# Eight-core transformer block: instruction orders, filler matmuls and the first unit's row maxima are changed

**Trace summary.** One profiled execution on the slowest core, in us unless ns is written; L12 is line 12 of the kernel. 1 busy time (PEld: TensorE's weight loads), 2 busy tenths in 40 slices (PEclk: granted clock), 3 DMA queues, 4 the chain that ended last, 5 costly groups with the idle time before them and its releaser, 6 DMA issues.

```text
span 224.1 us, 3927 instructions; the slowest of 8 cores (220.3 to 224.1 us)
## 1 busy us (share of the span) xinstructions
PE 194.3 (87%) x1364; PEld 138.7 (62%) x1364; DVE 164.7 (73%) x450; ACT 111.2 (50%) x232; POOL 38.5 (17%) x43
## 2 busy tenths in 40 slices
PE   1867599997789999979989999999999999977754
PEld 0755475476556766646767777666867777845531
DVE  4697930369995996386899997624788779999773
ACT  3456458730688228665652345845542432542341
POOL 7427844670000000020000100000000010110100
PEclk9999755566799999999999999999999999999996
DMA  6999999469320002260100000001000000000001
GB/s 121 278 306 315 234 228 236 135 136 271 116 72 3 0 0 79 53 136 8 44 0 1 0 9 0 1 3 28 21 0 3 1 0 4 0 0 23 3 23 47
DMA packets 10139, 16.46 MB, mean 73 GB/s; under 512 B 2024, under 2 KB 7560, under 8 KB 9864
## 3 DMA queue, kind: packets, MB, share of 16 engines
q1 hardware_dynamic: 8856, 14.64, 23.8%
q10 hardware_dynamic: 1264, 1.57, 3.0%
HBM read 12.44 MB, written 2.88 MB: 68 GB/s over the span
## 4 chain that ended last, share of the span: by engine, by line
PE 49%; DVE 28%; issue 8%; DMA 5%; SPq 5%; ACT 3%; POOL 1%; POOLq 0%; ACTq 0%; DVEq 0%
PE GU L1281 14%; DVE mneg L861 9%; PE Y L1301 8%; PE OD L1232 7%; SPq L523 4%; DVE taken L893 3%; PE S L1208 3%; DMA proj<-in_w_proj 2%; PE GU L1289 2%; DVE work L954 2%; PE GU L1313 2%; DMA taken<-od_sb 2%; PE Y L1130 2%; PE S L1244 1%; DVE work L938 1%
## 5 line engine op out<-in xcount | busy, mean ns | idle before, releaser
L1281 PE MATMUL GU<-wgu_h,yT_split 128*128 128x512 f32 (+1 forms) x144 | 52.8, 416 | 0.3
L1301 PE MATMUL Y<-wd,work 128*128 128x256 f32 x136 | 35.1, 384 | 0.1
L861 DVE TENSOR_REDUCE mneg<-S 128x4 f32<-128x1024 f32 x27 | 32.2, 1219 | 2.0 <-PE S L1178 1.7
L644 ACT ACTIVATE E<-S 128x1024 f32<-128x1024 f32 x30 | 29.7, 1025 | 7.8 <-PE S L1208 4.8
L1281 PEld LDWEIGHTS GU<-wgu_h,yT_split 128*128 128x128 f32 x144 | 27.4, 194 | 9.7 <-issue 2.4
L1281 PE MATMUL GU<-wgu_l,yT_split 128*128 128x512 f32 (+1 forms) x72 | 28.0, 389 | 0.0
L1301 PEld LDWEIGHTS Y<-wd,work 128*128 128x128 f32 x136 | 23.9, 190 | 4.1 <-issue 0.8
L681 ACT ACTIVATE work<-GU 128x256 f32<-128x256 f32 (+1 forms) x36 | 13.4, 373 | 23.9 <-PE GU L1281 23.9
L938 DVE SCALAR_TENSOR_TENSOR work<-work,GU 128x256 f32<-128x256 f32 (+1 forms) x36 | 14.5, 402 | 12.6 <-ACT work L681 12.4
L690 ACT COPY work<-GU 128x256 f32<-128x256 f32 (+1 forms) x36 | 13.0, 361 | 21.5 <-PE GU L1289 21.2
L568 POOL TENSOR_TENSOR wgu_l<-late,wgu_h 128x1024 fp32r<-128x1024 f32 (+1 forms) x9 | 20.0, 2243 | 9.8 <-ACT wgu_h L604 9.7
(11 more groups left out here) (206 smaller groups left out, 328.5 us busy)
## 6 DMA issues: line engine op xcount, KB each, us to landing
late<-in_w_gu SPq DMA_DIRECT2D x8, 512.0 KB, 7.0
wd<-in_w_d SPq DMA_DIRECT2D x1, 2176.0 KB, 13.0
aug<-rows SPq DMA_DIRECT2D x8, 192.0 KB
late<-in_w SPq DMA_DIRECT2D x1, 1408.0 KB, 8.0
rows<-xs SPq DMA_DIRECT2D x4, 256.0 KB, 5.2
aug<-rows ACTq DMA_DIRECT2D x4, 192.0 KB
taken<-od_sb SPq DMA_DIRECT2D x24, 32.0 KB, 1.9
late<-in_w SPq DMA_DIRECT2D x1, 640.0 KB, 5.8
```

The costliest lines, as they stand in the source:

```text
L644: act.activation(E[m % 2][:, g0:g0 + 2, :, :].rearrange("p a b c -> p a (b c)"), score_buffer(u, "X", k)[:, :, :], ACT.Exp, scale=float(DH ...
L861: dve.tensor_reduce(dst, score_buffer(u, "H", k)[:, :, :].rearrange("p v (c l) -> p v c l", c=2), AX.X, ALU.max, negate=True).then_inc(s1_ ...
L1281: ins = pe.matmul(GU[m % 2][:, 0:width], b[:, c, :], a[:, at:at + width], start=(i == 0), stop=(i == len(parts) - 1))
L1301: ins = pe.matmul(Y[:, 0:L], hT[m % 3][:, i * P:(i + 1) * P], wd[:, e, :], start=(e == 0), stop=(e == NX - 1))
```

**Old kernel.**

- median of 3 runs: 226.36 us (225.79 to 226.53)
- profiled execution, its own time: 226.05 us
- its span, slowest core (all: 220.3 to 224.1): 224.1 us
- TensorE busy: 194.3 us (87%)
- VectorE busy: 164.7 us (73%)
- ScalarE busy: 111.2 us (50%)
- GpSimd busy: 38.5 us (17%)
- mean granted TensorE clock, core 0: 0.922

**Computes.**

```python
x = x + L0_xattn(_layernorm(x), ctx, ctx, gamma)      # 8 heads over the feature axis, softmax over 256
x = x + L0_ffn(_layernorm(x), ...)                    # router: 4 of 16 SwiGLU experts, and one shared expert
x = x + L1_xattn(_layernorm(x), ctx, ctx, Wq, Wk, Wv, Wo)
x = x + L1_ffn(_layernorm(x), w1, w2, w3)             # rmsnorm, int8-like activations, ternary weights

def L0_xattn(q, k, v, gamma):                         # (B, 64, 256), dq = 8
    qk = jnp.einsum('bhdq,bhdl->bhql', qh, kh) * scale
    sm = jax.nn.softmax(qk, axis=-1)
    return gamma * jnp.einsum('bhql,bhdl->bhdq', sm, vh)

def L0_ffn(x, ...):                                   # H = 256, I = 128, E = 16
    scores = jax.nn.sigmoid(x @ gate_w.T)
    _, topk_idx = lax.top_k(scores + expert_bias, 4)
    topk_w = scores[topk_idx] / sum(scores[topk_idx])
    for each expert e:                                # all are computed, weights of the unchosen are zero
        acc += cw[:, e] * (silu(x @ wg.T) * (x @ wu.T) @ wd.T)
    return acc + shared_expert(x)

def L1_ffn(x, w1, w2, w3):                            # H = 704
    return bitlinear(silu(bitlinear(x, w1)) * bitlinear(x, w2), w3)
```

**Patch.** The lists of SP, GpSimd (POOL), ScalarE (ACT), VectorE (DVE) and TensorE (PE) are permuted; no operation of the computation is added or dropped. On TensorE the number of filler matmuls (W) of unit 0 goes from 24 to 26, and they stand elsewhere; the 14 of unit 3, behind the last expert, are gone. In the first unit the reduces of the row maxima write their results into the first 32 columns of the PSUM tensor `OD` instead of `mneg`, and the two operations that split them read them there. `0D24` and `0D25` of TensorE come to stand behind the last expert together, and of VectorE's work between `3J0` and `3D0` some is exchanged. In the diff, the lists of POOL and ACT and the first part of DVE's are cut out.

```diff
@@ -48,49 +48,48 @@
 RING = True
 ORDER = {
     "SP": """
-    0N0 0N1 1N1 2N0 0L2 1N0 0L0 0L1 0I1 0L3 2N1 0L9 0L4 3N0 0L6 0L5 0L7 0L8 2A2 2A3 0I0 3N1 2P0 0L10 0L11 1M0
-    3A2 2M0 3A3 1G0 3P0 2G0 3M0 3G0 0D25 1D25 2D25 3D25
+    0N0 0N1 0L3 1N0 0L0 2N0 1N1 0I1 0L2 0I0 0L1 2N1 0L4 3N0 0L5 0L6 3N1 0L8 2A2 0L7 2A3 2P0 0L10 0L11 1M0 0L9
+    2M0 1G0 3A2 3A3 3P0 2G0 3M0 3G0 0D25 1D25 2D25 3D25
     """,
...
     "DVE": """
...
-    1E4 0C10 1Y4 1E5 2R1 3H4 1Y5 3H5 0D0 1E6 0D3 1Y6 3H6 3H7 1E7 0D4 1Y7 0D5 0D9 0D6 2R2 0D7 0D8 3M0 1E8 1Y8 2R4
-    0D12 2E0 2Y0 0D10 0D14 0D13 0D15 2R5 2E1 2R6 2Y1 2E2 0D16 2Y2 1J0 0D28 1C0 2E3 2Y3 2E4 2Y4 1C1 1C4 2E5 2Y5
-    2E6 2Y6 0D17 1C6 3F0 3R0 3R1 1C7 2E7 2Y7 2E8 2Y8 3R2 1C9 3R4 3R5 3R6 3E0 3E1 3Y0 3Y1 0D18 2J0 0D19 0D20 0D21
-    0D26 0D22 0D27 3E2 3Y2 3E3 3Y3 2C0 1C10 2C1 3E4 3Y4 3E5 3Y5 1D0 2C4 3E6 3Y6 0D23 1D3 1D4 2C6 1D9 1D5 1D6 1D7
-    1D8 2C7 2C9 3E7 3Y7 1D10 2C10 2D0 2D3 3E8 1D12 3Y8 1D13 2D4 2D5 1D14 1D15 2D6 1D16 2D7 2D9 2D8 1D17 1D28
-    2D10 3J0 1D18 3C0 1D19 1D20 2D12 3C1 2D13 1D21 2D16 1D26 1D22 2D14 2D15 3C4 2D17 2D28 0D25 2D18 1D27 2D19
-    3C6 2D20 2D21 2D26 3C7 2D22 2D27 3C10 3D0 3D3 3D4 3D5 3D6 3D7 1D23 3D8 3D9 1D25 2D23 3D10 3D12 3D13 3D14
-    3D15 3D16 3D17 3D28 3D18 3D19 3D20 3D21 3D22 3D26 3D23 3D27 2D25 3D25
...
+    3H4 3H5 1E5 2R0 1Y5 3H6 0C9 3H7 1E6 1Y6 0C10 2R1 0D0 1E7 0D3 1Y7 2R2 0D4 0D5 0D6 0D7 0D8 1E8 1Y8 3M0 2R4 0D9
+    2E0 0D10 0D12 2Y0 0D13 0D14 0D15 2R5 2R6 2E1 2Y1 1J0 2E2 2Y2 1C0 2E3 2Y3 1C1 2E4 2Y4 1C4 2E5 2E6 2Y5 2Y6
+    0D16 3F0 1C6 2E7 3R0 1C7 0D28 2E8 2Y7 3R1 2Y8 3R2 3R4 3R5 0D17 3R6 3E0 0D18 3Y0 3E1 3Y1 1C9 2J0 2C0 2C1 3E2
+    3Y2 3E3 3Y3 1C10 1D0 1D3 3E4 3Y4 0D19 3E5 2C4 1D4 3Y5 3E6 0D20 0D21 0D22 2C6 1D5 0D26 3Y6 1D6 2C7 2C9 3E7
+    1D9 1D7 3Y7 1D8 0D27 2C10 2D0 3E8 3Y8 2D3 2D4 1D10 1D12 1D13 1D14 2D9 2D5 1D15 2D6 2D7 2D8 3J0 2D10 3C0 2D12
+    3C1 2D13 2D14 2D15 2D16 1D17 1D16 3C4 1D28 2D17 1D18 2D28 1D19 0D23 1D20 3C6 1D21 2D18 1D22 3C7 1D26 1D23
+    2D19 1D27 3C10 3D0 3D3 0D25 3D4 3D5 2D20 3D6 3D9 3D7 3D8 2D21 1D25 2D23 2D26 3D10 2D22 3D12 3D13 3D14 3D15
+    2D27 3D16 3D17 3D28 3D18 3D19 3D20 3D21 3D22 3D26 3D27 2D25 3D23 3D25
     """,
     "PE": """
-    0K0 0W0 0W1 0O0 0O1 0H0 0C2 0H2 1C2 0H4 0H6 1K0 0W2 0W3 0W4 0W5 0M0 0W6 0X0 0W7 0W8 0W9 0W10 0X2 0V0 0X4 0V1
-    0X6 0W11 0V2 1H0 0V3 1H2 0W12 0G0 0W13 2K0 0W14 1H4 0W15 0W16 0W17 0W18 0W19 0W20 1H6 0W21 0R1 0R3 1M0 2H0
-    0E0 0E1 1X0 0T0 0W22 0W23 0S0 0T1 1X2 1V0 0E2 1X4 0E3 0T2 0Z0 2H2 0Z1 0E4 2H4 0T3 0Z2 0E5 2H6 0Z3 0T4 1V1
-    0E6 2M0 1V2 1X6 0T5 0Z4 0Z5 2X0 1V3 0T6 0E7 2X2 0E8 0T7 2V0 0Z6 2X4 0T8 0Z7 0Z8 2V1 2X6 2V2 0C3 1R1 0C4 1R3
-    2V3 3H0 1E0 1E1 0C6 2C2 1T0 0C7 1E2 1T1 1Z0 1E3 1T2 1Z1 3H2 1E4 1T3 3K0 1E5 0C10 1Z2 3H4 1T4 1Z3 1E6 2R1 1T5
-    1Z4 3H6 1E7 1T6 1Z5 1E8 2R3 3M0 1T7 1Z6 0D11 2E0 0D12 0D14 1T8 1Z7 2E1 3X0 2T0 1Z8 2E2 2T1 3X2 3V0 2E3 2T2
-    2Z0 3X4 2E4 2T3 2Z1 3V1 3X6 2E5 1C3 3V2 3V3 2Z2 2T4 1C4 2E6 2Z3 2Z4 1C6 2T5 3C2 1C7 2Z5 2T6 2E7 2E8 3R1 2Z6
-    2T7 3R3 2T8 3E0 3E1 2Z7 2Z8 3T0 3T1 3E2 3E3 3Z0 3T2 1C10 0D24 3T3 3E4 3E5 2C3 3Z1 3T4 2C4 3E6 3Z2 3T5 2C6
-    3E7 2C7 3T6 1D11 3Z3 2C10 1D12 3E8 1D14 3Z4 3T7 3Z5 3T8 3Z6 3Z7 3Z8 2D11 2D12 3W0 3W1 3C3 2D14 3C4 3W2 3W3
-    3W4 3W5 0D25 3C6 3C7 3C9 3C8 1D24 3W6 2D24 3W7 1D25 3W8 3D11 3D12 3D14 2D25 3W9 3W10 3W11 3W12 3W13 3D24
-    3D25
+    0W0 0W1 0K0 0W2 0O0 0O1 0C2 0H0 0H2 0W3 0W4 1C2 0W5 0H4 0H6 1K0 0W6 0W7 0W8 0M0 0W9 0X0 0W10 0W11 0W12 0X2
+    0V0 0X4 0V1 0X6 0V2 1H0 0V3 1H2 0G0 0W13 2K0 1H4 0W14 0W15 0W16 0W17 0W18 1H6 0R1 0W19 0W20 0W21 0R3 0W22
+    1M0 2H0 0W23 0E0 0E1 1X0 0W24 0W25 0T0 0S0 0T1 1X2 0E2 1V0 1X4 0E3 0T2 2H2 0E4 0Z0 0Z1 2H4 0T3 1V1 0E5 2H6
+    0T4 0Z2 0E6 2M0 0Z3 1X6 0Z4 0T5 1V2 1V3 2X0 0E7 0T6 0Z5 0E8 2X2 0Z6 2V0 0T7 0T8 2X4 0Z7 0Z8 2V1 2X6 2V2 0C3
+    1R1 0C4 1R3 2V3 3H0 1E0 1E1 0C6 2C2 1T0 0C7 1Z0 1T1 1E2 1E3 1Z1 1T2 3H2 1T3 1E4 1Z2 3H4 1E5 1T4 1Z3 3H6 1E6
+    1T5 1Z4 1E7 0C10 1Z5 1T6 3K0 2R1 1E8 1T7 2R3 3M0 2E0 0D11 1Z6 1T8 0D12 0D14 2E1 2T0 1Z7 3X0 2E2 1Z8 2T1 3X2
+    3V0 2E3 3X4 3V1 2Z0 2T2 2Z1 3X6 2E4 2T3 1C3 3V2 3V3 1C4 2T4 2E5 2E6 2Z2 1C6 2T5 2Z3 2T6 2E7 2E8 1C7 3C2 2Z4
+    2Z5 3R1 2T7 2T8 3R3 2Z6 3E0 3E1 2Z7 3T0 2Z8 3T1 3E2 3E3 3Z0 3Z1 3T2 2C3 1C10 3T3 3E4 3E5 2C4 3T4 3Z2 3E6 3T5
+    2C6 3E7 2C7 3Z3 3T6 3Z4 2C10 3E8 3T7 1D11 3Z5 1D12 1D14 3T8 3Z6 3Z7 3Z8 2D11 2D12 2D14 3C3 3C4 3C9 3C6 0D24
+    3C7 3C8 1D24 0D25 1D25 3D11 3D12 3D14 2D24 2D25 3D24 3D25
     """,
 }
 
@@ -857,13 +856,15 @@
                 if k == 0 and u > 0:
                     dve.wait_ge(mhl_ready.sem, mhl_ready.at(u - 1))
                 dve.wait_ge(s1_ready.sem, s1_ready.at(u, k))
-                dst = mneg[:, :, :].rearrange("p c (g s) -> p g c s", g=4)[:, g0:g0 + 2, :, s]
+
+                kept = OD[:, 0:32].rearrange("p (c h) -> p c h", c=2) if u == 0 else mneg
+                dst = kept[:, :, :].rearrange("p c (g s) -> p g c s", g=4)[:, g0:g0 + 2, :, s]
                 dve.tensor_reduce(dst, score_buffer(u, "H", k)[:, :, :].rearrange("p v (c l) -> p v c l", c=2),
                                   AX.X, ALU.max, negate=True).then_inc(s1_read.sem, 1)
                 if k == 7:
                     dve.wait_ge(s1_read.sem, s1_read.at(u, k))
                     if u == 0:
-                        maxima = mneg[:, :, :].rearrange("p c (g s) -> p c g s", g=4)
+                        maxima = kept.rearrange("p c (g s) -> p c g s", g=4)
                         high, low = (mhl_0[:, :, :, 4 * i:4 * i + 4] for i in range(2))
                     else:
                         if u > 1:
```

More of the change, by code:

```diff
@@ L50 @@
     "SP": """
-    0N0 0N1 1N1 2N0 0L2 1N0 0L0 0L1 0I1 0L3 2N1 0L9 0L4 3N0 0L6 0L5 0L7 0L8 2A2 2A3 0I0 3N1 2P0 0L10 0L11 1M0
-    3A2 2M0 3A3 1G0 3P0 2G0 3M0 3G0 0D25 1D25 2D25 3D25
+    0N0 0N1 0L3 1N0 0L0 2N0 1N1 0I1 0L2 0I0 0L1 2N1 0L4 3N0 0L5 0L6 3N1 0L8 2A2 0L7 2A3 2P0 0L10 0L11 1M0 0L9
+    2M0 1G0 3A2 3A3 3P0 2G0 3M0 3G0 0D25 1D25 2D25 3D25
     """,
     "POOL": """
-    0I0 0A0 0I1 0I2 1A0 0I3 2A0 0U0 0U1 0U2 0U3 0U4 0U5 0U6 0U7 0U8 3A0 0R0 0C0 1R0 2R0 0D2 1C0 0D17 3R0 2C0 1D2
-    2D2 1D17 3C0 2D17 3D2 3D17
+    0I0 0A0 0I1 0I2 0I3 1A0 0U0 2A0 0U1 0U2 0U3 0U4 0U5 0U6 0U7 0U8 0R0 3A0 1R0 0C0 2R0 0D2 1C0 3R0 0D17 2C0 1D2
@@ L57 @@
+    2D2 3C0 1D17 2D17 3D2 3D17
     """,
     "ACT": """
[L59 to L66, removed]
+    0A2 0K0 0A3 0O0 1A2 1A3 0U0 0C2 1P0 0U1 0U2 1P1 1C2 0U3 1P2 2A3 1K0 0U4 0U5 0U6 2A2 0X0 0X1 0X2 0X3 0X4 0X5
+    0X6 0X7 0U7 0G0 0U8 2K0 3A2 0R2 0R3 0Q0 0E0 0Q1 0E1 1X0 1X1 0T0 0T1 1X2 1X3 0E2 1X4 1X5 0T2 0E3 0E4 3A3 0T3
@@ new lines @@
+    0T4 0E5 0E6 0Q3 1X6 1X7 0T5 0Q4 1G0 2X0 0T6 2X1 0E7 0E8 2X2 2X3 0T7 0T8 2X4 2X5 2X6 2X7 0C3 1R2 1R3 2G0 1E0
+    0C5 0C6 1E1 1T0 2C2 1T1 1E2 1E3 1T2 1T3 1E4 1E5 1T4 1T5 1E6 1E7 0Q5 1T6 2R2 3K0 1T7 1E8 2R3 0D11 2E0 1T8
+    0D12 0D14 2T0 2E1 3X0 3X1 2T1 3X2 3X3 2E2 2E3 3X4 3X5 2T2 3X6 0D16 3X7 2E4 1C3 2T3 3G0 2T4 1C5 2E5 2E6 2T5
+    0D28 2T6 2E7 1C6 2E8 3C2 3R2 3R3 2T7 2T8 3E0 3E1 3T0 3T1 3E2 3E3 3T2 3T3 3E4 2C3 3E5 3T4 2C5 3E6 3T5 2C6 3E7
+    3T6 3E8 1D11 1D12 3T7 1D14 1D16 3T8 2D11 2D12 1D28 2D14 2D16 3C3 2D28 3C5 3C6 0D24 1D24 3D11 3D12 3D14 3D16
@@ L67 @@
+    3D28 2D24 3D24
     """,
     "DVE": """
[L69 to L72, removed]
-    1E4 0C10 1Y4 1E5 2R1 3H4 1Y5 3H5 0D0 1E6 0D3 1Y6 3H6 3H7 1E7 0D4 1Y7 0D5 0D9 0D6 2R2 0D7 0D8 3M0 1E8 1Y8 2R4
@@ L79 @@
-    3C6 2D20 2D21 2D26 3C7 2D22 2D27 3C10 3D0 3D3 3D4 3D5 3D6 3D7 1D23 3D8 3D9 1D25 2D23 3D10 3D12 3D13 3D14
-    3D15 3D16 3D17 3D28 3D18 3D19 3D20 3D21 3D22 3D26 3D23 3D27 2D25 3D25
+    0I0 0A0 0I1 0A2 0A1 0A3 0I4 0O1 1A0 0I2 1A1 0I5 0I3 2A0 0H0 1A2 0H1 1A3 0H2 2A1 0H3 0H4 0H5 0H6 0H7 0M0 3A0
+    2A2 2A3 1H0 1H1 1H2 1H3 0F0 0Q0 0R0 1H4 1H5 0R1 1H6 1H7 0R4 1M0 0R2 2H0 2H1 0E0 0R5 0R6 0E1 0Y0 0Y1 0S0 0Q3
+    3A1 0E2 0Y2 0E3 2H2 2H3 0Y3 0E4 2H4 2H5 0Y4 2H6 2H7 3A2 2M0 0E5 0Y5 0Q4 0E6 0Y6 0Q5 0E7 3A3 0Y7 0E8 0Y8 1F0
@@ new lines @@
+    1R0 0J0 0C0 1R1 0C1 0C4 1R2 1R4 3H0 1E0 3H1 1R5 1Y0 0C6 1R6 1E1 1Y1 0C7 2F0 1E2 1Y2 1E3 1Y3 3H2 3H3 1E4 1Y4
+    3H4 3H5 1E5 2R0 1Y5 3H6 0C9 3H7 1E6 1Y6 0C10 2R1 0D0 1E7 0D3 1Y7 2R2 0D4 0D5 0D6 0D7 0D8 1E8 1Y8 3M0 2R4 0D9
+    2E0 0D10 0D12 2Y0 0D13 0D14 0D15 2R5 2R6 2E1 2Y1 1J0 2E2 2Y2 1C0 2E3 2Y3 1C1 2E4 2Y4 1C4 2E5 2E6 2Y5 2Y6
+    0D16 3F0 1C6 2E7 3R0 1C7 0D28 2E8 2Y7 3R1 2Y8 3R2 3R4 3R5 0D17 3R6 3E0 0D18 3Y0 3E1 3Y1 1C9 2J0 2C0 2C1 3E2
+    3Y2 3E3 3Y3 1C10 1D0 1D3 3E4 3Y4 0D19 3E5 2C4 1D4 3Y5 3E6 0D20 0D21 0D22 2C6 1D5 0D26 3Y6 1D6 2C7 2C9 3E7
```

**Effect.** The kernel now needs 2.6% more time.

The changed kernel is slower: 232.25 us median of four executions (231.0 to 234.87) against 226.21 us (225.79 to 226.53) for the kernel before, a ratio of 1.0255 with a 95% interval of 1.0184 to 1.0326. The profiled execution took 231.0 us; its span on the slowest core is 229.0 us, and the eight cores lie between 221.6 and 229.0 us, where before they lay between 220.3 and 224.1 us. Medians are over all executions; ratios and intervals leave out those in which the cores of one die ran at a lower clock for longer (one of the four here, which leaves 231.0, 231.62 and 232.88 us), and where only two are left, both are given and no ratio.

A forecast was written before the change was run, and what follows sets the result against it. TensorE at half clock was taken to bound the first unit's attention, TensorE the stretch to the last expert, VectorE the tail. Gains of 1.9 + 0.3 + 0.7 + 0.4 less 1.0 made 2.3 us: 224.1 us, range 221.4 to 227.4.

The forecast's parts named there:

- The prediction's own way to the slower side: First attention and tail: half clock lasts longer, adding some 3 us of PE-bound work, 227.6 us; chance of slower 0.20.
- Fewer fillers in the first attention: First unit's attention: three fillers for four (about 0.5 us), two single ones dropped (0.73 us each), 1.9 us less to router.
- This should reach the end.: First unit's router to last expert: TensorE is nearly always busy, so the 1.9 us gain should carry through.
- Row maxima in PSUM: First unit: writing the maxima to PSUM changes next to nothing, as the reduces still read 1,024 columns each.
- The projection weights sooner: Start of the kernel: projection weights load behind two large loads, not three; worth 0 to 1 us, counted as 0.3.
- Behind the last expert: VectorE bounds; exchanged work ahead of 3D0 saves net 0.7 us, and 0D24 no longer ahead of the last experts 0.4.
- The clock in the tail: Last unit's chain: without the end fillers the clock falls some 8 us earlier, costing about 1 us more.

**Why the prediction was wrong.**

**Main cause.** ScalarE's new list splits the experts' weight groups 5 and 6 ahead of the first unit's exponentials, and the last of these groups (6, in the new load order) landed only at 30.3 to 34.3 us; ScalarE runs its list in order, so the exponentials stood behind that wait, and TensorE behind them. ScalarE was idle for 5.63 us on the slowest core, and the first exponential started at 31.6 to 35.6 us and not at 30.1 to 30.7 us. With the split of group 6 alone moved behind the fourth exponential, the changed kernel took 228.69 us in the median and not 232.25; with the splits of groups 5 and 6 alone moved ahead in the kernel before, that one went from 226.02 to 229.53 us (ratio 1.0172, 1.0115 to 1.0229). There ScalarE waited for group 5, which the old load order sends behind group 6. The step of the prediction that failed was leaving ScalarE's list out: it took the first unit's attention as limited by TensorE at half clock, and counted 1.9 us of fewer fillers there as off the path to the router, but in the changed kernel TensorE was busy for only 13.56 of the 18.00 us from 28 to 46 us on the slowest core. The answer could be read beforehand. In the trace of the kernel before, core 0, groups 6 and 5 were issued at 24.6 and 25.0 us, waiting for GpSimd to free their buffers, and landed at 29.7 and 32.4 us; with one more cast (1.0 us) that makes 33.4 us as an estimate for the first exponential, which stood at 30.15 us, and the changed list of ScalarE has both splits ahead of it.

The prediction's own way to the slower side (the fillers or later arrivals hold the half clock on in the first attention, the clock drops right behind the experts, 227.6 us) had the places right and the mechanism wrong. Up to the first expert product the clock was at half for 33.4 us in the mean, against 26.0 before, and in the tail for 7.9 us against 4.0; but moving one operation of ScalarE, with all fillers where they were, took most of the loss away. The 3 us that it names, on top of the forecast of 224.1 us, also make 227.1 and not 227.6 us.

**Fewer fillers in the first attention (1.9 us).** The direction held. With the split moved back, the stretch from the first exponential to the quotient took 14.9 us in the mean, against 16.5 before: 1.6 us less. It can't be given to the fillers alone: in the kernel before with early splits, which has all of its fillers, the stretch was 14.9 us as well, and four of them then ran inside the wait. The clock moves it more: in the kernel before it took from 14.8 us, on a core that was back at full clock at 35 us, to 19.2 us on core 0, at half clock until 49 us. The prediction read its half clock from core 0; in the mean over the cores only 9.2 of the 16.5 us were at half clock, and 8.3 of the 14.9 with the split moved back.

**"This should reach the end."** It did not. Between the sums of units 1 and 3 the cores took 56.8 us in the mean and not 55.2, with TensorE at full clock in both. On core 7 TensorE was busy for 54.73 of 55.28 us before and for 55.27 of 56.77 us after. Its waits there, in the changed kernel, are in the next lines; before, there was one, of 0.2 us.

```profile
PE S L1350 <- DVE late L984: 0.8, 1, 0.8
PE S L1263 <- ACT yT L661: 0.4, 1, 0.4
```

The first is the second attention of unit 1, where the new order has the turned probabilities used before VectorE has copied them. So about 1 us is new waiting, and 0.5 us is work that now stands ahead of the last expert. The product into the router's path also came later: quotient to first expert product 11.4 us against 10.6. The gains up to the sums of units 0 and 1 (0.8 and 0.4 us in the mean) little more than pay for that. Ahead of the sum of unit 1, on six of the eight cores, TensorE further waited 1.0 to 2.3 us for the fourth unit's operand rows, which SyncE now sends and fetches behind other work; before, none waited. Core 2, with the longest of these waits, first the wait and then the clock behind it:

```profile
PE S L1179 <- DMA aug<-rows: 2.3, 1, 2.3
```

```profile
106.00:108.00 2.00, 2.00 (x14) 0.50 0.21 49
```

From the sum of unit 0 to that of unit 1 this core took 45.4 us, the others 42.8 to 43.7 us. With the old lists up to the first expert product no core waited for these rows for as much as 1 us; no run moved them alone.

**Row maxima in PSUM.** "Next to nothing" is right for the reduces, 1,217 ns each into SBUF and 1,223 to 1,226 ns into PSUM. It left out the cast behind them, which splits the maxima. From SBUF it took 0.18 us on three cores of the kernel before and 0.29 to 0.39 us on the other five; on these it began while GpSimd was splitting weights, and ended 0.03 to 0.05 us behind that split. From PSUM it took 0.19 us on every core of every run, also in the midst of such a split. With the early splits in the kernel before, core 1, and in the changed kernel, core 1, each time GpSimd and then VectorE:

```profile
22.29 4.66 POOL L566 TENSOR_TENSOR wgu_l<-late,wgu_h 128x1024 fp32r<-128x1024 f32 x2
25.80 1.18 DVE L870 CAST work<-mneg 128x32 fp32r<-128x32 f32 x1
```

```profile
21.48 9.28 POOL L567 TENSOR_TENSOR wgu_l<-late,wgu_h 128x1024 fp32r<-128x1024 f32 x4
25.59 0.19 DVE L873 CAST work<-OD 128x32 fp32r<-128x32 f32 x1
```

The first split pair ends at 26.95 us, the cast at 26.98. With the old lists up to the first expert product and the maxima in PSUM, the first exponential started at 29.9 us in the mean against 30.3, so the write to PSUM is worth up to about 0.4 us at the start.

**The projection weights sooner (0.3 us).** Not separated: with the split moved back the first exponential started at 29.4 us in the mean against 30.3 before, 0.9 us for all that changed in the front, the maxima in PSUM included.

**Behind the last expert (0.7 us gained, and 0.4 us for `0D24`).** The wrong way round. From `3J0` to `3C10` it took 11.4 us at full clock, against 11.0; and from there to the end 14.5 against 13.7 to 14.1. VectorE's work between `3J0` and `3C10` did shrink, from 10.2 to 9.8 us, but VectorE waited more. The 0.4 us of `0D24` is not to be seen either: in front of the last expert TensorE's work grew, as told above. VectorE in the changed kernel, core 5:

```profile
202.94 0.52 DVE L1064 SCALAR_TENSOR_TENSOR late<-late,S 128x352 f32<-128x352 f32 x1 [0.68 <-ACT late L746]
203.37 0.41 DVE L973 TENSOR_SCALAR z<-xr,c_mv,c_rstd 128x256 f32<-128x256 f32 x1
...
214.31 0.47 DVE L1097 SCALAR_TENSOR_TENSOR xr<-S,rs,xr 128x256 f32<-128x256 f32 x1
214.70 0.20 DVE L1016 TENSOR_SCALAR rs<-rs 128x1 f32<-128x1 f32 x1
```

An operation of unit 2 that waits for ScalarE stands in front of the last unit's normalised `z`, which comes 2.40 us behind the sum and not 2.09. The addition of unit 0, the 0.47 us that the prediction took as gone from this stretch, went behind `3D3`, and there it stands in the last unit's own chain of small operations.

**The clock in the tail (1.0 us).** Right in kind, but not on every core. In the changed kernel the clock fell near 208 us on two of the eight cores, on one of them for the rest of the run, and at 215 us or later on the other six, the slowest core among them (222 us). On core 3 of the changed kernel, from 208 to 224 us:

```profile
208.00:224.00 16.00, 12.05 (x52) 0.50 0.07 24
```

There the last two stretches took 27.7 us, against 25.9 us where the clock held: 1.8 us, on the cores that it strikes. Before, the clock fell for good near 219 us on the slowest core, and on two others it was at half for 3.4 us from 202 us on, in spite of the fillers. Over all profiled executions it fell between 200 and 210 us on 12 of 24 cores of the kernels without these fillers, and on 4 of 40 of those with them. The Trainium skill (TensorE: Matmul & The Clock Gate, What's actually happening) describes a clock gate that follows how busy the array has been. The traces agree as far as they go: core 3 lost the full clock where TensorE was busy for 1.77 of 4.00 us (204 to 208 us), but core 1, with 2.06 of 4.00 us, kept it.

**The sum.** Of 6.0 us, 3.6 are the early split (4.5 of 5.6 us by the means of the executions behind the ratios). The remainder is not shown. The later lists lose 1.5 us to `3J0` and 0.4 and 0.5 us behind it at full clock, but with the split moved back the new front wins as much: in the profiled execution of that run the cores ended at 219.8 us in the mean, as before (219.7). The 2.4 us that its median lies above the kernel before go with the clock: the slowest core had 0.880 to 0.887 in five of six executions, against 0.911 to 0.922 before. That the new order causes this, by its waits and the missing fillers, is likely but was read from traces and not separated by a run.

**What to carry to other kernels.**

When a fixed order is changed, go through every in-order engine for the first operation that depends on a transfer: take from the trace when that very transfer landed, on every core and not only on the slowest, and compare it with the new place of the use. A median over all loads of a kind does not do: two loads issued 0.4 us apart landed 2.7 us apart here. One token, 5.63 us of waiting, outweighed all that TensorE's list had gained. And count work moved between units by what it stands in front of, not by its sum; the same 0.47 us was free in one place and on the last unit's chain in another.

**What the runs showed of the hardware.**

- The time that a 512 KB load takes to land differs from core to core in the same execution: in the changed kernel group 6 took 7.6 to 10.4 us from its issue, and landed at 30.3 to 34.3 us. With the exponential behind it, its start spread over 4.0 us (31.6 to 35.6 us), and over 0.5 us before. A program that is timed by its slowest core pays for the worst of eight.
- A filler costs nothing in an idle stretch and its full length elsewhere: ten filler matmuls took 1.38 us at full clock in the kernel before, in front of a wait; ten took 2.42 us at half clock in front of the last unit's turn.
- A VectorE cast of 32 elements per partition from SBUF that began during a GpSimd operation ended 0.03 to 0.05 us behind it, on five cores of the kernel before and five of the one with early splits, and so took 0.29 to 1.18 us; begun behind it, it took 0.18 us. From PSUM it took 0.19 us either way.
- A wait of TensorE can cost more than its length: in the changed kernel the clock was at half for 3.4 us behind a wait of 2.3 us, and that stretch took 45.4 us against 42.8 to 43.7 us on the other cores.
